# Five stage buffers for the expert weights, and an earlier first list of nodes, in a graph layer with a mixture of experts

### What does this kernel compute?

```python
def gnn(h):                       # h = layernorm(x)
    h = h @ W_gcn                 # 512 -> 128
    h = segment_sum(h[src] * edge_weight[:, None], dst) + b_gcn
    return h @ W_fc.T + b_fc      # 128 -> 512

def ffn(x):                       # x = layernorm of the first residual
    probs = softmax(x @ Wr)       # 8 experts
    w, idx = top_k(probs, 2)
    ...
    for w1, w2, g in experts:     # 512 -> 256 -> 512
        acc += g[:, None] * (gelu(x @ w1) @ w2)
    return acc

x = x + gnn(layernorm(x))
x = x + ffn(layernorm(x))
```

### What was edited?

The ring of stage buffers has five entries instead of two, and the three arrays of the slot tiles that hold gathered rows, turned rows and results (`xt_in`, `xT_h`, `y_sb`) lie in its memory once the weights are split, so GpSimd waits for all sixteen splits before its first gather. Projections 4 and 5 and the logits come some units earlier, the norms of node tiles are made in pairs, and the numbers, slots, operands and list of round one stand some batches earlier. The last aggregate, combine, logits and projections, and the statistics and norms of node tiles 6 to 9, move from ahead of the slot tiles to between slot tiles 0 to 2. Round two's steps stand at slot tiles 2 to 6 instead of 0 to 4, and its list of nodes on TensorE follows at step 5, behind the step's down product.

```diff
--- before.py
+++ after.py
@@ -58,14 +58,17 @@
 
 
 
-FC_AFTER = [18, 20, 28, 30, 36, 38, 44, 46]
-LOGITS_AFTER = [3 * e + 5 for e in SUM_ENDS[:3]]
+FC_AFTER = [18, 20, 28, 30, 33, 35, 44, 46]
+LOGITS_AFTER = [3 * e + 3 for e in SUM_ENDS[:3]]
 LOGIT_NODES = [(0, COMPLETE[0]), (COMPLETE[0], COMPLETE[1]), (COMPLETE[1], COMPLETE[2]), (COMPLETE[2], COMPLETE[4]),
                (COMPLETE[4], TILES)]
 LOGIT_SUMS = [1, 2, 3, 5, 6]
 
 STATS_AFTER = [v // 2 + 3 for v in FC_AFTER[:6]]
-SCALE_AFTER = [b + 1 for b in STATS_AFTER]
+STATS_AFTER[4:] = [19, 20]
+SCALE_AFTER = [STATS_AFTER[1] + 3, STATS_AFTER[3] + 3, STATS_AFTER[5] + 2]
+STD_AT = [2 * STATS_AFTER[1] + 1, 2 * STATS_AFTER[3] + 1, 2 * STATS_AFTER[5] + 1]
+NORM_AT = [2 * b for b in SCALE_AFTER]
 W_SCALE = 4096.0
 W_MAX = 8.0
 WS = 256.0
@@ -80,6 +83,7 @@
 UNITS_IN = GROUP // UNIT
 assert GROUP % UNIT == 0 and UNIT * KEYS <= 512
 
+STAGES = 5
 HIGH_AFTER = [2 + 5 * n // 2 for n in range(2 * EXPERTS)]
 LOW_AFTER = [u // 2 + RING for u in HIGH_AFTER]
 assert LOW_AFTER[-1] < BATCHES
@@ -94,6 +98,7 @@
 SETUP_AFTER = copied_after(UNITS_IN + 1)
 SUM_AFTER = [copied_after(3 * e + 1) - 1 for e in SUM_ENDS[:4]]
 LG_AFTER = [copied_after(v) - 1 for v in LOGITS_AFTER]
+assert LG_AFTER[2] == 18
 assert max(SUM_AFTER + LG_AFTER) < BATCHES
 assert all(LG_AFTER[i] >= SUM_AFTER[i] for i in range(3))
 
@@ -224,7 +229,8 @@
         nmr = sb("nmr", [P, TILES])
         xn = sb("xn", [P, TILES, DIM])
         xT = sb("xT", [P, 2, KD, P])
-        stage = sb("stage", [P, 2, KD * FFN])
+        stage = sb("stage", [P, STAGES, KD * FFN])
+        stage_flat = stage[:, :, :].rearrange("p b d -> p (b d)")
         w1_h = sb("w1_h", [P, EXPERTS, 2, KD, FFN], F16)
         w2_h = sb("w2_h", [P, EXPERTS, 2, KF, DIM], F16)
 
@@ -283,8 +289,10 @@
         tile_b = sb("tile_b", [P, SLOT_TILES], F16)
         node_i = sb("node_i", [P, SLOT_TILES], I32)
         SB = 3
-        xt_in = sb("xt_in", [P, SB, DIM])
-        xT_h = sb("xT_h", [P, SB, 2, KD, P], F16)
+        assert STAGES * KD * FFN >= 3 * SB * DIM
+        xt_in, xT_h, y_sb = (stage_flat[:, i * SB * DIM:(i + 1) * SB * DIM] for i in range(3))
+        xt_in, y_sb = (a.rearrange("p (s d) -> p s d", s=SB) for a in (xt_in, y_sb))
+        xT_h = xT_h.bitcast(F16).rearrange("p (s h k n) -> p s h k n", s=SB, h=2, k=KD)
         adj_flat = adj[:, :, :, :].rearrange("p a b s -> p (a b s)")
         hid = adj_flat[:, 0:SB * FFN].rearrange("p (s f) -> p s f", s=SB)
         hid_h = adj_flat[:, SB * FFN:2 * SB * FFN].bitcast(F16).rearrange("p (s h k n) -> p s h k n", s=SB, h=2, k=KF)
@@ -308,7 +316,6 @@
         y_second += [xT[:, i, :, :].rearrange("p k n -> p (k n)") for i in range(2)]
         y_second += [xt_in[:, i, :] for i in range(2)]
         assert len(y_second) == TILES
-        y_sb = stage[:, :, :].rearrange("p b (a d) -> p (b a) d", d=DIM)
 
         ident = cst[:, C_ID:C_ID + P]
         iota = cst[:, C_IOTA:C_IOTA + P]
@@ -334,7 +341,7 @@
         s_out = sem("out_done")
         s_pad = sem("pads_cleared")
         s_clear = sem("aggregate_cleared")
-        s_stage = [sem("stage_in0"), sem("stage_in1")]
+        s_stage = [sem(f"stage_in{i}") for i in range(STAGES)]
         s_split = sem("expert_weights_split")
         s_whi = sem("expert_weights_high")
         dv = sem("vector_step")
@@ -451,11 +458,11 @@
             sp.dma_start(bT[:, :], b_fc.rearrange("(k p) -> p k", p=P), allow_slow_non_contiguous=True).then_inc(s_w, 16)
             for n in range(2 * EXPERTS):
                 e = n // 2
-                if n >= 2:
-                    sp.wait_ge(s_split, n - 1)
+                if n >= STAGES:
+                    sp.wait_ge(s_split, n - STAGES + 1)
                 w = w1[e].rearrange("(k p) f -> p k f", p=P) if n % 2 == 0 else w2[e].rearrange("(k p) d -> p k d", p=P)
-                sp.dma_start(stage[:, n % 2, :].rearrange("p (k f) -> p k f", k=KD if n % 2 == 0 else KF), w)\
-                  .then_inc(s_stage[n % 2], 16)
+                sp.dma_start(stage[:, n % STAGES, :].rearrange("p (k f) -> p k f", k=KD if n % 2 == 0 else KF), w)\
+                  .then_inc(s_stage[n % STAGES], 16)
 
 
             for t in range(TILES):
@@ -548,6 +555,7 @@
 
             pool.wait_ge(s_rowout[0], 16 * EARLY_NODES)
             pool.wait_ge(s_node, 1)
+            pool.wait_ge(s_split, 2 * EXPERTS)
             for m in range(EARLY_TILES):
                 fill_slots(m)
             pool.wait_ge(s_rowout[1], 16 * (TILES - EARLY_NODES))
@@ -601,9 +609,9 @@
             load_x(1)
 
             def split_high(n):
-                act.wait_ge(s_stage[n % 2], 16 * (n // 2 + 1))
+                act.wait_ge(s_stage[n % STAGES], 16 * (n // STAGES + 1))
                 dest = (w1_h if n % 2 == 0 else w2_h)[:, n // 2, :, :, :].rearrange("p s k f -> p s (k f)")
-                act.activation(dest[:, 0, :], stage[:, n % 2, :], ACT.Copy, scale=WS).then_inc(s_whi, 1)
+                act.activation(dest[:, 0, :], stage[:, n % STAGES, :], ACT.Copy, scale=WS).then_inc(s_whi, 1)
 
             def copy_xg(t):
                 act.wait_ge(s_xg_ps, t + 1)
@@ -675,12 +683,12 @@
                 m = tiles_in(g) * SPAN
                 act.activation(part_h[0:m, :], AGG[0:m, 0:HID], ACT.Copy).then_inc(s_agg, 1)
 
-            def node_std(t):
-                act.wait_ge(s_mv, 3 + t + 1)
-                act.activation(std[:, t:t + 1], mv[:, t, 1:2], ACT.Sqrt, bias=eps).then_inc(s_std, 1)
+            def node_std(i):
+                act.wait_ge(s_mv, 3 + 2 * i + 2)
+                act.activation(std[:, 2 * i:2 * i + 2], mv[:, 2 * i:2 * i + 2, 1], ACT.Sqrt, bias=eps).then_inc(s_std, 1)
 
             def node_norm(t):
-                act.wait_ge(s_rstd, 3 + t + 1)
+                act.wait_ge(s_rstd, 3 + t // 2 + 1)
                 act.activation(xn[:, t, :], xs[:, t, :], ACT.Identity, bias=nmr[:, t:t + 1],
                                scale=rstd[:, t:t + 1]).then_inc(s_xn2, 1)
 
@@ -695,19 +703,15 @@
                 if v == UNITS_IN:
                     act.wait_ge(s_wfcT_ps, 1)
                     act.activation(wfcT[:, :], FC_OF[0][:, :], ACT.Copy).then_inc(s_wfcT, 1)
-                for t in range(6):
-                    if v == 2 * STATS_AFTER[t] + 1:
-                        node_std(t)
-                    if v == min(2 * SCALE_AFTER[t] + 1, UNITS - 1):
-                        node_norm(t)
+                for i in range(3):
+                    if v == STD_AT[i]:
+                        node_std(i)
+                    if v == NORM_AT[i]:
+                        node_norm(2 * i)
+                    if v == NORM_AT[i] + 1:
+                        node_norm(2 * i + 1)
                 if v in HIGH_AFTER:
                     split_high(HIGH_AFTER.index(v))
-            node_std(6)
-            node_norm(6)
-            copy_agg(ALL_GROUPS - 1)
-            for t in (7, 8):
-                node_std(t)
-                node_norm(t)
 
             def turned_high(m):
                 act.wait_ge(s_turn, m + 1)
@@ -742,7 +746,13 @@
                     if i < b:
                         turned_high(i)
                     if i == 0:
-                        node_std(9)
+                        copy_agg(ALL_GROUPS - 1)
+                        node_std(3)
+                        node_norm(6)
+                        node_norm(7)
+                    if i == 2:
+                        node_std(4)
+                        node_norm(8)
                         node_norm(9)
                     if a + 1 <= i <= b:
                         gelu(i - 1)
@@ -942,7 +952,7 @@
             def split_low(n):
                 dve.wait_ge(s_whi, n + 1)
                 dest = (w1_h if n % 2 == 0 else w2_h)[:, n // 2, :, :, :].rearrange("p s k f -> p s (k f)")
-                dve.scalar_tensor_tensor(out=dest[:, 1, :], in0=stage[:, n % 2, :], scalar=WS, in1=dest[:, 0, :],
+                dve.scalar_tensor_tensor(out=dest[:, 1, :], in0=stage[:, n % STAGES, :], scalar=WS, in1=dest[:, 0, :],
                                          op0=ALU.mult, op1=ALU.subtract).then_inc(s_split, 1)
 
             def add_sum(i):
@@ -962,8 +972,8 @@
                 step(dve.tensor_tensor(xs[:, t, :], FC_OF[t % 2][:, :], xs[:, t, :], ALU.add))
                 norm_stats(t, t + 1)
 
-            def node_scale(t):
-                norm_scale(t, t + 1, 3 + t)
+            def node_scale(i):
+                norm_scale(2 * i, 2 * i + 2, 3 + i)
 
             def logit_map():
                 dve.wait_ge(s_mb_ps, 1)
@@ -1153,29 +1163,21 @@
                 for t in range(6):
                     if b == STATS_AFTER[t]:
                         node_stats(t)
-                    if b == SCALE_AFTER[t]:
-                        node_scale(t)
+                if b in SCALE_AFTER:
+                    node_scale(SCALE_AFTER.index(b))
                 if b in LOW_AFTER:
                     split_low(LOW_AFTER.index(b))
                 if b == LG_AFTER[2]:
```

(62 more changed lines are left out.)

### What did one profiled run look like?

The page is one execution under the profiler, slowest core; times in us unless marked ns, Lnnn a source line. Parts: engine busy times, 40 slices in busy tenths (PEclk is TensorE's granted clock), DMA queues, the critical chain, the costliest instruction groups (busy, mean ns, idle before and its releaser), DMA issues.

```text
span 266.5 us, 5241 instructions
## 1 busy us (share of the span) xinstructions
PE 210.7 (79%) x1831; PEld 174.8 (66%) x1831; DVE 174.6 (66%) x388; ACT 116.2 (44%) x242; POOL 73.5 (28%) x79
## 2 busy tenths in 40 slices
PE   0588889999999769691959948999799999998200
PEld 0588779999899569671947625767575777775000
DVE  1497894798993896349997768962346375356224
ACT  3166554446464164322321626343566555554000
POOL 3123370331230300000100232221323752553260
PEclk9999967899999959777797985899999999999955
DMA  6997592232450231202600372325444798786664
GB/s 201 311 268 140 89 142 81 79 107 73 141 158 0 79 115 51 77 0 79 231 8 2 125 229 80 121 87 194 118 160 157 218 292 259 243 263 196 241 184 137
DMA packets 22458, 38.21 MB, mean 143 GB/s; under 512 B 3238, under 2 KB 9324, under 8 KB 22432
## 3 DMA queue, kind: packets, MB, share of 16 engines
q1 hardware_dynamic: 15328, 21.61, 23.9%
q0 software_dynamic: 4960, 14.04, 20.9%
q10 hardware_dynamic: 2144, 2.20, 2.9%
HBM read 26.37 MB, written 11.47 MB: 142 GB/s over the span
## 4 chain that ended last, share of the span: by engine, by line
PE 52%; DVE 21%; ACT 9%; DMA 8%; issue 6%; POOL 1%; ACTq 1%; POOLq 0%; DVEq 0%
PE bank L1376 13%; PE bank L1496 9%; PE bank L1519 9%; PE bank L1349 8%; PE bank L1477 3%; DMA stage<-in_L_ffn_W 3%; DMA wgr<-in_L_ffn_Wr 3%; DVE stats L775 2%; PE bank L1402 2%; DVE w_h L945 2%; PE bank L1282 2%; PE bank L1506 2%; DVE one_src L876 2%; ACT adj L670 2%; ACT w_h L606 1%
## 5 line engine op out<-in xcount | busy, mean ns | idle before, releaser
L1376 PE MATMUL bank<-xg,adj 128*126 128x128 f32 (+1 forms) x320 | 48.5, 318 | 10.4 <-ACT adj L670 10.2
L1376 PEld LDWEIGHTS bank<-xg,adj 128*126 128x126 f32 (+1 forms) x320 | 45.5, 225 | 11.6 <-ACT adj L670 11.5
L1349 PEld LDWEIGHTS bank<-key_w,one_src 128*128 128x128 f16 x648 | 40.0, 116 | 10.3 <-issue 4.5
L1349 PE MATMUL bank<-key_w,one_src 128*128 128x60 f16 x648 | 43.2, 235 | 4.2 <-DVE key_w L883 1.9
L519 POOL TENSOR_SCALAR one_dst<-cst,dval 128x128 f32<-128x128 f32 x16 | 20.7, 1436 | 87.3 <-PE bank L1393 87.3
L525 POOL DMA_INDIRECT xt_in<-x_rows,node_i x24 | 22.9, 953 | 56.6 <-PE bank L1477 39.6
L1496 PE MATMUL bank<-w_h,xT_h 128*128 x288 | 38.0, 285 | 0.4 <-issue 0.3
L1519 PE MATMUL bank<-w_h,adj 128*128 x144 | 35.0, 379 | 1.5 <-DVE adj L1191 1.3
L1496 PEld LDWEIGHTS bank<-w_h,xT_h 128*128 128x128 f16 x288 | 28.9, 101 | 5.6 <-issue 1.4
L670 ACT ACTIVATE adj<-bank 128x420 f32<-128x420 f32 (+1 forms) x47 | 23.9, 522 | 18.1 <-PE bank L1349 18.0
L1191 DVE TENSOR_TENSOR adj<-bank,adj 128x256 f16<-128x256 f32 x24 | 10.2, 424 | 31.4 <-ACT adj L729 29.2
(11 more groups left out here) (180 smaller groups left out, 282.2 us busy)
## 6 DMA issues: line engine op xcount, KB each, us to landing
stage<-in_L_ffn_W SPq DMA_DIRECT2D x16, 512.0 KB, 3.7
y_slots<-stage SPq DMA_DIRECT2D x24, 256.0 KB, 2.8
xs<-in_L_gnn_b_fc POOLq DMA_DIRECT2D x10, 256.0 KB, 6.6
x_rows<-xn SPq DMA_DIRECT2D x10, 256.0 KB, 2.8
out<-xn SPq DMA_DIRECT2D x9, 256.0 KB
xs<-in_x ACTq DMA_DIRECT2D x2, 768.0 KB, 8.3
xs<-in_x SPq DMA_DIRECT2D x1, 768.0 KB
xt_in<-x_rows,node_i POOLq DMA_INDIRECT x24, 4.0
```

The source lines that it names most:

```text
L1349: ins = pe.matmul(o, one_src[:, r, q, :, u], key_w[:, r, q, :, :, k, u].rearrange("p h s -> p (h s)"), start=(k == 0), stop=(k == 1))
L1376: ins = pe.matmul(AGG[0:m, 0:HID], adj[:, g % 2, b, 0:m], xg[:, b, 0:HID], start=(b == 0), stop=(b == TILES - 1))
```

### What were the times without the change?

| | |
|---|---|
| time, median of 3 runs | 266.42 us (266.07 to 267.12) |
| profiled execution, its own time | 268.77 us |
| span of the profiled execution | 266.5 us |
| TensorE matmuls busy | 210.7 us (79%) |
| VectorE busy | 174.6 us (66%) |
| ScalarE busy | 116.2 us (44%) |
| GpSimd busy | 73.5 us (28%) |
| mean granted TensorE clock | 0.892 |

### What happened to the run time?

The kernel now needs 1.5% less time.

The changed kernel took 262.05 us (median of 6 runs, 260.88 to 263.68), the kernel before on the same chip 266.77 us (264.03 to 268.25). The ratio is 0.9846, 95% interval 0.9804 to 0.9888: 1.5% faster, where 12.5 us or 4.7% had been forecast, and just above the stated range of 248 to 261 us.

The account below looks back on a forecast made before the run. The prediction took VectorE's work to limit the gain in the edge stage and summed 266.4 - 11 - 2 + 0.5 = 253.9 us. It predicted 254.0 us, between 248.0 and 261.0, with faster at 0.92.

Parts of the forecast that it names:

- The edge stage: Aggregates from about 88 us on: five buffers end the waits for expert-weight loads; 16 us possible for TensorE, 11 us counted.
- The bound: VectorE limits the edge stage: only about 14 us of the 60 from 90 to 150 us idle, its work not reduced.
- The order behind the edges: Slot tiles: earlier round one list, projections and norms between first tiles, 3.46 us VectorE wait avoided; 2 us gained.
- The start: Kernel start: three more weight loads compete with the node loads; 0.5 us lost.
- The end: The tail behind the last slot tile stays as it was.
- The strongest way to the other side: Last aggregate waits for first gather, six slot tiles stretch 2 us each, VectorE paces edge stage: 268 us; slower 0.04.

### Why was the prediction wrong?

Direction right, size wrong: 12.5 us were forecast, 4.7 us measured (266.77 to 262.05 us, ratio 0.9846, interval 0.9804 to 0.9888). The main cause: in the profiled pair the change ends the edge stage 11.7 us earlier, and the new order of the work behind it gives 5.8 us of that back, all of it as idle time of TensorE (14.8 instead of 8.8 us from the start of the last aggregate of 21 tiles to the end of the last down product, with 95.5 and 95.7 us of matmuls). With this order alone put back as it was (leftover aggregate, projections and node statistics ahead of the slot tiles, the second list of nodes dealt at slot tiles 0 to 4), and all else of the change kept, the kernel took 255.30 us against 267.87 us of the kernel before, a ratio of 0.9561 (0.9491 to 0.9631); the distance to the whole change's 0.9846, measured on another chip, is 7.6 us of 266.8.

**The edge stage, 11 us forecast.** The prediction let the waits for the loads go and took VectorE's own work as the limit. The size was right by the traces: the last aggregate of 21 tiles starts at 132.23 instead of 143.92 us, 11.7 us earlier. 5.6 us of this are idle time of TensorE and 6.1 us busy time, at a granted clock of 0.95 instead of 0.88 up to that point. As the trace of before is of an execution 2.0 us above the median, 11.7 us is rather too much. The bound was right as well. VectorE was busy 19.74 us from 90 to 120 us before and is busy 28.93 us of these 30 us after, and TensorE now waits 6.7 us for VectorE's operands where it had waited 10.2 us for adjacency copies.

**The credit for it is not the buffers' alone.** The prediction gave the whole term to the five stage buffers, because ScalarE waited 15.2 us for loads and TensorE behind it. With the whole change but the old ring of two, ScalarE still waits 15.1 us for loads, and the last aggregate of 21 tiles nevertheless starts at 133.40 us; the kernel took 261.55 us. With the five buffers alone it starts at 134.87 us. Either part alone takes 9 to 10.5 us out of the edge stage, and both together 11.7 us, all against the same trace of before: the terms don't add. A wait that the prediction left unread says why this is so. VectorE stood still for ScalarE's standard deviations, in this line of the waits of the kernel before:

```profile
DVE rstd L784 <- ACT std L680: 15.5, 8, 4.1
```

These 15.5 us fall to 11.0 us with the five buffers alone and to 0.3 us with the whole change, whose norms are scaled in pairs and at least two batches after the statistics. They are gone too where the change keeps a ring of two. The chain of waits of the kernel before, in order of time, shows how the two hang together:

```profile
102.66 0.70 DVE xs L962
103.39 0.71 DVE stats L775
104.30 1.12 DVE w_h L945
105.43 4.14 DMA stage<-in_L_ffn_W
109.60 1.06 ACT w_h L606
110.66 0.43 ACT adj L670
111.13 4.63 PE bank L1376 x20
```

The same chain passes at 88.50 us through a standard deviation, at 88.72 us through its reciprocal on VectorE, at 88.99 us through the split and at 90.24 us through the load. Vector work delays the split (`w_h` on DVE), the split releases the buffer and so the load, the load holds ScalarE, and what ScalarE then does late, the adjacency copy and the standard deviation, holds TensorE and VectorE. It is a loop through three engines and a transfer. The buffers cut it at the load, the later norms take the standard deviation out of it, and once it is cut in either place, VectorE's own work is near the limit: from 90 to 120 us it is busy 27.47 us with the five buffers alone and 28.22 us with the ring of two and the new order, 19.74 us before. That the buffers alone, or the new order alone, get most of the gain is measured. That it is through this loop is read from the chain and the waits; the new order also moves projections, logits and round one's steps forward, and no run has the paired norms by themselves. A page of the Trainium skill bears on it, PSUM — Partial Sum Buffer, section "Engine vs sequencer instructions": the queues of ScalarE, VectorE and GpSimdE are strict FIFO. The trace agrees: in the kernel before the split at 93.96 us had waited 5.28 us, and two adjacency copies ran directly behind it.

**The order behind the edges, 2 us forecast as a gain.** This is the step that failed. The prediction expected the second slot tile's transposition to lose its wait of 3.46 us for VectorE, and put the moved work and the later second list at nothing. That wait did go, but new ones of more than twice its size came. In the profiled pair the time from the start of the last aggregate of 21 tiles to the end of the last down product grew from 104.5 to 110.3 us: a loss of 5.8 us where 2 us were to be gained. Three things show in the trace of the changed kernel:

- TensorE has its very last aggregate, the one with 54 rows, listed behind the first slot tile's transposition, and that waits for a gather. So it stands idle for 4.96 us with ready work behind it, and then runs that aggregate in 3.67 us, where 2.39 us were enough with the work ahead of the wait. The same order keeps VectorE idle for 7.26 us until the first transposed tile comes.
- ScalarE's last standard deviation comes behind the first gelu, and a table is loaded for the square root and again for the next gelu:

```profile
153.40 1.28 ACT L688 ACT_TABLE_LOAD   x1
154.70 0.30 ACT L688 ACTIVATE std<-mv,cst 128x2 f32<-128x2 f32 x1
155.42 1.52 ACT L692 ACTIVATE xn<-xs,nmr,rstd 128x512 f32<-128x512 f32 x2 [0.43 <-DVE nmr L795]
156.96 1.28 ACT L727 ACT_TABLE_LOAD   x1
158.25 0.38 ACT L727 ACTIVATE adj<-bank 128x256 f32<-128x256 f32 x1
```

  TensorE waits 2.64 us for that gelu. With the square root left out the wait is 1.08 us, and the time to the end of the last down product 2.5 us shorter in the trace; the time of that run (261.29 us, ratio 0.9746, 0.9659 to 0.9834) overlaps the whole change's and does not settle the amount.
- The second list of nodes is dealt one to two slot tiles later. It stands at 173.40 us, only 1.6 us earlier than before (175.00 us), though the edge stage had ended 11.7 us earlier, and TensorE waits 2.26 us for its operands (0.27 us before). The prediction said that this list's gather had some room. It had, as TensorE waits for no gather but the first, but the vector work ahead of the list had not.

By the timed runs the moved leftover work costs 3.5 us of this (262.67 us with the whole change, 259.17 us with that work ahead of the slot tiles, same chip). In their traces TensorE's idle time falls from 15.1 to 10.6 us, while its busy time grows from 95.85 to 97.6 us. From there to the kernel at 0.9561, which also deals the second round as before, it is some 4.4 us (0.9726 less 0.9561, of 266 us). That this is the price of the later dealing is not shown: the two ratios are from two chips, their intervals (0.9637 to 0.9814 and 0.9491 to 0.9631) hardly part, and in the traces only 1.2 us of the distance are idle time and 5.2 us the same matmuls at a clock of 0.94 instead of 1.00. Executions of the two kernels with like mean clocks are some 2.7 us apart (258.05 and 257.86 us against 255.22 and 255.38 us).

**The start, 0.5 us forecast as a loss.** The prediction put this down to the three more weight loads there. The first edge product comes at 31.10 instead of 30.53 us, which is of that size, but it moved by 0.4 us between two profiles of the changed kernel alone (30.69 us in the other). In all, it comes at 30.53 to 31.35 us in the six profiles with five buffers and at 30.53 and 30.67 us in the two with two, so a loss of about that size is likely and not shown.

**The end, forecast as unchanged.** Behind the last down product the pair shows 18.1 us before and 16.5 us after. The other six profiles have 16.2 to 18.0 us there, so these 1.5 us are not shown to come from the change.

**The strongest way to the other side.** As a case against itself, at 268 us, the prediction named the right place: the last aggregate behind the first gather, and vector work that stretches each of the first six slot tiles by 2 us. The first came true, with 4.96 us of idle TensorE. Of the second the trace shows one wait of 2.26 us for the list's operands. The prediction should have put the first into the sum and not only beside it. Its other half, that VectorE's own chain and not the loads paces the edge stage so that nothing comes back, did not hold: that stage gave 11.7 us.

**What stays open.** The profiles of before and after are 7.8 us apart and the medians 4.7 us, so the terms read from this pair hold some 3 us that lie between executions and not between kernels. Up to the last aggregate of 21 tiles the granted clocks differ (0.88 and 0.95), behind it they don't (0.95 in both), so these 3 us are sooner in the 11.7 than in the 5.8. How the loss behind the edges divides between table loads, list and clock is not settled beyond the numbers above.

### What carries over to other kernels?

Before crediting a wait to one resource, look for the loop that it may be part of. Here ScalarE waited 15.2 us for loads and VectorE 15.5 us for ScalarE; more buffers alone gave 9 us, a new order with the old buffers 10.5 us, and both together 11.7 us. When a stage ends earlier, the engines' fixed order decides how much arrives. Keep ready work ahead of an instruction that waits for a transfer (4.96 us of idle TensorE here), keep a square root from standing between two gelus (two table loads of 1.28 us), and move a list with the stage that it follows (2.26 us). The change with the old order behind the edges was worth 12.6 us, and 4.7 us as it was made, on different chips.

### What did the runs show of the hardware?

A load of ScalarE's function table took 1.28 us, and the next activation started right behind it (table load at 153.40 us, activation at 154.70 us, 0.02 us later). The Trainium skill, in ScalarE: Activation LUTs, section "What ACT_TABLE_LOAD costs", gives about 1283 ns for the load and about 1380 ns for a drain, 2.66 us for every change of set. The trace agrees with the first figure; here there was no such drain, neither between the copy that ended at 153.39 us (start 152.79, 0.60 us) and the load nor behind the load, and the measurement decides.

The same 20 matmuls of the last aggregate, the one with 54 rows, took 3.67 us where TensorE had been idle for 4.96 us just before the first slot tile's transposition, and 2.39 us where it had run without a gap. The granted clock while they ran was 0.64 in the first case, so mostly the lower level of 1.2 GHz, and 1.00 in the second, the full 2.4 GHz. The four kernels with that idle time ran them in 3.64 to 3.92 us, the four without it all in 2.39 us, so the idle time was followed by 1.3 to 1.5 us more in the block behind it.
